# Attention block with a routed feed-forward on one core: banks of the turns, order of the maxima products, reciprocals and the last DMAs

## The chip, the cores and the metric

One NeuronCore of one Trainium2 chip runs the whole program; the other cores are idle. The metric is device time in microseconds (us) of one execution, the median over several runs. Engines are called PE (TensorE matmul; PEld its weight loads), DVE (VectorE), ACT (ScalarE), POOL (GpSimd) and SP (SyncE, which here only issues DMAs). Each runs its own queue in order and waits on semaphores.

## The reference

```python
x = x + tanh(g_xattn) * attention(layernorm(x), ctx)      # 8 x 256 tokens of 128
x = x + tanh(g_ffn)   * ffn(layernorm(x))

# attention: 16 heads of 64, keys and values of 256 context tokens and 128 memory slots
q = queries @ wq + bq ; k = [ctx @ wk + bk ; mk] ; v = [ctx @ wv + bv ; mv]
out = softmax(q k^T / 8) v @ wo + bo

# ffn: softmax over 8 experts, best 2, their weights normalised and times 2.5
y = sum_e combine[t, e] * (silu(x wg_e) * (x wu_e)) wd_e  # 176 hidden each
y = y + (silu(x sg) * (x su)) sd                          # shared, 352 hidden
```

Most products are made in a split precision: an operand is a high part and a low part, and three products stand for one.

## The kernel before

The 2048 tokens are four **blocks** of 512 (two sequences each). Attention runs over 32 **pairs** of heads (8 per block), numbered n = 0 to 31 through all blocks; four pairs share one output projection. The feed-forward runs over 56 chunks of 128 hidden columns (14 per block), and starts when the last pair ends.

The order of work on every engine is written out as a table of numbers. In `PE_TURN`, `ACT_TURN`, `DVE_TURN`, `POOL_TURN` and `SP_TURN` each letter is a kind of step and has an entry (every, at): step i is due at every x i + at, in units of one pair. The feed-forward's steps (f and a letter) are due at F0 + 0.222 x position. `FIRST_`, `LAST_` and `LATE_` tables give single steps another due time, and `last=` adds steps. The function `turns` sorts all of it, and each engine issues its steps in that order, each behind the waits that its function writes. So within an engine nothing overtakes.

The steps that matter here, with the line of the kernel before:

- **M** (four per pair, PE L604): scores of a quarter of the queries, only for their maxima; DVE L1089 takes the maximum of each. `T` on DVE (L1098 to L1104) turns the pair's maxima, and `N` on SP (L479, four DMAs) brings them as rows into `shift`.
- **S** (three per pair, PE L626, L620, L642; called S0, S1, S2): the scores again, transposed, with the maxima subtracted by L620, which needs N's rows. ACT L887 takes exp of each (E). S0 is over the memory slots, S1 and S2 over the context.
- **A** (three per pair, PE L658, L665): the weighted values, after the exps; ACT L896 copies them out (T on ACT).
- **K, Q, V** (PE L574, L587): projections two pairs ahead. ACT makes the high part (L873, L869), DVE the low part (L1065, L1060) and the values with their bias (L1078).
- **D** on POOL (L1374, L1378): sums the exps over the three key tiles; **P** (PE L679) reduces two pairs of those sums to the denominators. **R** on DVE (L1114, eight pieces of 64 columns per four pairs) inverts them, **B** on SP (L469, two DMAs per pair) broadcasts them to `r_bc`, **C** on POOL (L1384) multiplies, **H** on ACT (L901) and **B** on POOL (L1388) split the result, and **O** (PE L691) projects.
- Turns of the token blocks, once per block: **c** (context), **x** (normalised tokens), **Z** (attention's result), **L** (the normalised sum; ACT L920 copies it last), and **G** (router logits).
- At the end of attention: `wd` on SP (L484 to L489, ten DMAs) loads the down weights, `sel` on SP (L496) the selector, which ACT L953 converts. fG, fU, fD on PE are gate, up and down products; `fL` on ACT is silu (L960), `fA` and `fB` split the hidden (ACT L968, POOL L1423).

**Banks.** PSUM has eight banks: three doubles (0 and 1, 2 and 3, 4 and 5), `bank_o` (6) and `bank_s` (7). `take_single` and `take_double` make a step wait until the step before it on the same bank has been read. S0 and S2 use the first double, S1 the third; M uses the second double three times and then the third. K and Q use the halves of the third. The turns and O use bank 3, the second half of the second double:

```python
S_DOUBLE, M_DOUBLE = (0, 2, 0), (1, 1, 1, 2)
```

In a **period** PE issues A of pair n, K and Q of n + 2, a turn or O if one is due, V, and then S of n + 1 interleaved with M of n + 2. In 20 of the periods (`SHORT`: n mod 8 in 2, 3, 4, 6, 7 for the M) S0 comes ahead of the first M on PE, and V ahead of the first maximum on DVE; in the others it is the other way round.

## Time and profile before

| | us |
|---|---|
| median of 3 runs (518.35, 520.84, 520.2) | 520.2 |
| profiled execution, its own time | 517.47 |
| its span, first to last instruction | 515.7 |
| PE busy in it | 482.9 |
| DVE, POOL, ACT busy | 367.3, 355.5, 274.8 |
| mean granted PE clock | 0.996 |

The sum of the prediction is made against the profiled execution. Its time is 1.8 us over its span, and 2.7 us below the median of the runs. Attention takes the first 376 us of the span, the feed-forward the rest.

How to read it: a row of the timeline has the start and the length in us, engine, line, operation, the tiles out<-in, the shapes and the number of merged instructions; in brackets stands how long the engine was idle before it and what released it. Ends of matmuls are modelled, so a short wait of PE often shows as a later start only. In the timeline of SP a row is the issue of DMAs, not their transfer.

### The profile page before, as it was taken

The page shows a single profiled execution, that of the slowest core. Times are in us where ns is not written, and L with a number is a line of the kernel's source. Part 1 is how long each engine was busy: PE and PEld are TensorE (multiplying, and loading weights), DVE is VectorE, ACT ScalarE, POOL GpSimd, SP SyncE. Part 2 cuts the span into 40 slices and gives each one's busy share as a digit, 9 for nine tenths or more (in the row PEclk, how much of TensorE's full clock was granted, in tenths as well). Part 3 has the DMA queues.
Part 4 walks back from the last instruction along what each step waited for, and adds up shares of the span by engine and source line. Part 5 has one row for each costly group of instructions (what it writes and reads, how often), then busy time and mean ns, then how long its engine had stood idle before and what let it go on. Part 6 is the DMA issues. An engine that isn't in the chain of part 4 may idle for free.

```text
span 515.7 us, 9397 instructions
## 1 busy us (share of the span) xinstructions
PE 482.9 (94%) x3339; PEld 332.3 (64%) x3339; DVE 367.3 (71%) x726; ACT 274.8 (53%) x397; POOL 355.5 (69%) x280
## 2 busy tenths in 40 slices
PE   7799999999899999999899999998879999999997
PEld 3465666566566566666666666655447777787885
DVE  3766587667567867758977778898639669668763
ACT  3464545544463554656256456644375584465653
POOL 4354656984697599478749966934699797765663
PEclk9999999999999999999999999999999999999999
DMA  8500002300500320050423005002600510000000
GB/s 288 166 2 3 2 2 42 43 1 2 84 2 1 45 40 2 9 76 2 141 43 42 2 1 83 2 2 39 115 5 2 72 25 6 3 20 1 0 23 21
DMA packets 22079, 18.80 MB, mean 36 GB/s; under 512 B 5784, under 2 KB 17168, under 8 KB 22032
## 3 DMA queue, kind: packets, MB, share of 16 engines
q1 hardware_dynamic: 20832, 16.08, 17.3%
q10 hardware_dynamic: 1200, 2.12, 1.2%
q8 instruction: 27, 0.44, 0.4%
q14 instruction: 20, 0.16, 0.1%
HBM read 8.62 MB, written 1.05 MB: 19 GB/s over the span
## 4 chain that ended last, share of the span: by engine, by line
PE 55%; DVE 23%; issue 7%; SPq 6%; ACT 4%; DMA 3%; POOL 1%; DVEq 0%; POOLq 0%; ACTq 0%
PE double L732 10%; PE bank_o L665 8%; DVE double L1089 7%; PE double L604 6%; PE double L574 6%; PE bank_o L756 5%; PE bank_o L658 4%; PE double L642 4%; SPq L469 2%; PE double L620 2%; PE double L691 2%; PE bank_s L679 2%; SPq L479 2%; PE double L626 2%; DVE qk L1065 2%
## 5 line engine op out<-in xcount | busy, mean ns | idle before, releaser
L1089 DVE TENSOR_REDUCE double<-double 128x2 f32<-128x768 f32 x124 | 116.6, 963 | 34.8 <-PE double L604 34.2
L887 ACT ACTIVATE probs<-double 128x1024 f32<-128x1024 f32 x96 | 97.3, 1026 | 68.3 <-PE double L620 46.2
L1374 POOL TENSOR_TENSOR psum_keys<-probs 128x1024 f32<-128x1024 f32 x32 | 77.4, 2418 | 50.2 <-ACT probs L887 28.3
L1378 POOL TENSOR_TENSOR psum_keys<-psum_keys,probs 128x1024 f32<-128x1024 f32 x32 | 77.0, 2407 | 4.6
L1423 POOL TENSOR_TENSOR qk<-ffn_work,qk 128x512 fp32r<-128x512 f32 x42 | 55.1, 1314 | 23.6 <-ACT qk L968 23.3
L642 PE MATMUL double<-qk 64*128 64x256 f32 x768 | 69.8, 313 | 0.0
L665 PE MATMUL bank_o<-probs,v_sb 128*64 128x256 f32 x512 | 60.9, 379 | 2.3 <-ACT probs L887 2.3
L1384 POOL TENSOR_TENSOR o_raw<-o_raw,r_bc 128x512 f32<-128x512 f32 x24 | 30.6, 1283 | 42.5 <-DMA r_bc<-recip 42.5
L665 PEld LDWEIGHTS bank_o<-probs,v_sb 128*64 128x64 f32 x512 | 36.7, 137 | 34.7 <-issue 15.1
L642 PEld LDWEIGHTS double<-qk 64*128 64x128 f32 x768 | 57.4, 191 | 1.9
L604 PE MATMUL double<-qk 64*128 64x384 f32 x256 | 48.1, 408 | 10.3 <-DVE double L1089 1.5
L732 PE MATMUL double<-xT,wqk 128*128 128x512 f32 x192 | 54.4, 398 | 1.4 <-ACT ffn_work L960 1.0
L1065 DVE SCALAR_TENSOR_TENSOR qk<-double,bk,qk 128x512 fp32r<-128x512 f32 x32 | 23.7, 741 | 42.0 <-ACT qk L873 42.0
L1232 DVE TENSOR_TENSOR ffn_work<-double,ffn_work 128x512 f32<-128x512 f32 x42 | 28.6, 684 | 31.2 <-ACT ffn_work L960 17.8
L960 ACT ACTIVATE ffn_work<-double 128x512 f32<-128x512 f32 x56 | 33.2, 595 | 29.9 <-PE double L732 29.7
L756 PE MATMUL bank_o<-qk,wvs 128*128 128x512 f32 x112 | 44.1, 399 | 0.9 <-POOL qk L1423 0.9
L896 ACT ACTIVATE o_raw<-bank_o 128x512 f32<-128x512 f32 x24 | 14.4, 600 | 56.5 <-PE bank_o L665 56.5
L620 PE MATMUL double<-shift,top_row 64*128 64x512 bf16 x192 | 36.3, 390 | 7.8 <-DMA shift<-nmax_t 4.0
L732 PEld LDWEIGHTS double<-xT,wqk 128*128 128x128 f32 x192 | 35.5, 188 | 11.2 <-DVE ffn_work L1232 1.8
L732 PE MATMUL double<-xT,cT 128*128 128x512 f32 x144 | 41.0, 393 | 0.0
L604 PEld LDWEIGHTS double<-qk 64*128 64x128 f32 x256 | 22.7, 186 | 24.0 <-DVE double L1089 13.2
L658 PE MATMUL bank_o<-probs,mem_v 128*64 128x512 f32 x128 | 34.5, 618 | 0.0
(177 smaller groups left out, 882.3 us busy)
## 6 DMA issues: line engine op xcount, KB each, us to landing
r_bc<-recip SPq DMA_DIRECT2D x64, 128.0 KB, 3.6
shift<-nmax_t SPq DMA_DIRECT2D x128, 1.0 KB
x_tok<-in_x SPq DMA_DIRECT2D x4, 256.0 KB, 5.0
ffn_work<-in_ctx SPq DMA_DIRECT2D x4, 256.0 KB, 8.1
out<-ffn_work SPq DMA_DIRECT2D x3, 256.0 KB, 2.2
ffn_work<-in_L_ffn_w_gate SPq DMA_DIRECT2D x1, 704.0 KB, 4.4
ffn_work<-in_L_ffn_w_up SPq DMA_DIRECT2D x1, 704.0 KB, 5.9
bv_room<-in_L_ffn_w_down SPq DMA_DIRECT2D x8, 88.0 KB, 3.4
```

What stands on the lines that cost most here:

```text
L604: ins = nc.tensor.matmul(bank[:, hh, 0:T], q_of(gp, 0)[rows, c * P:(c + 1) * P], k_high(gp)[rows, at:at + T], start=True, stop=True)
L620: ins = nc.tensor.matmul(bank[:, hh, :], top_row[heads[hh], :], shift[heads[hh], gp % 2, :], start=start, stop=stop)
L642: ins = nc.tensor.matmul(bank[:, hh, cols], keys[rows, :], q_of(gp, qs)[rows, cols], start=False, stop=(bb == BB - 1 and k == 2))
L658: ins = nc.tensor.matmul(bank_o[hh * DK:(hh + 1) * DK, :], mem_v[:, h * DK:(h + 1) * DK], probs[:, 0, hh, :], start=True, stop=False)
L665: ins = nc.tensor.matmul(bank_o[hh * DK:(hh + 1) * DK, cols], v_sb[:, g % 2, 2 * bb + j - 1, at:at + DK], probs[:, j, hh, cols], start=Fal ...
L732: ins = nc.tensor.matmul(bank, gate_up(w, ws, chunk(n)), xT[:, xs, block(n // NJ)], start=(k == 0), stop=(k == 2))
L756: ins = nc.tensor.matmul(bank_d[:, :], wd_parts[wpart][:, chunk(n), :], hid_parts[:, n % RING, hs, :], start=(n % NJ == 0 and k == 0), sto ...
L887: nc.scalar.activation(probs[:, j, :, :], double_of("S", n)[:, :, :], ACT.Exp).then_inc(att["exped"], 1)
L1089: nc.vector.tensor_reduce(nmax_of(gp)[:, c:c + CH + 1:CH], double_of("M", n)[:, :, 0:T], axis=AX.X, op=ALU.max, negate=True).then_inc(att[ ...
L1374: nc.gpsimd.tensor_tensor(total, probs[:, 0], probs[:, 1], ALU.add).then_inc(att["summed1"], 1)
L1378: nc.gpsimd.tensor_tensor(total, total, probs[:, 2], ALU.add).then_inc(att["summed"], 1)
L1423: nc.gpsimd.tensor_tensor(hid_parts[:, n % RING, 1, :], hid[n % RING], hid_parts[:, n % RING, 0, :].bitcast(F32), ALU.subtract).then_inc(f ...
```

## The change

Five edits, all of them to the tables:

```diff
-SHORT = [n for n in range(2, PAIRS) if n % NPAIR in (2, 3, 4, 6, 7)]
-LAST_PE = {**{("M", CH * n): n - 0.95 for n in SHORT}, ("Z", NBLK - 2): PAIRS - 1.36, ...
+LAST_PE = {("Z", NBLK - 2): PAIRS - 1.36, ...
-LAST_DVE = {**{("V", n): n - 1.04 for n in SHORT}, ("X", NBLK - 2): PAIRS - 1.3, ...
+LAST_DVE = {("X", NBLK - 2): PAIRS - 1.3, ...
-        SINGLE = {"c": 3, "x": 3, "Z": 3, "L": 3, "G": 3, "O": 3, "V": 6, ..., ("V", 0): 4, ("V", 1): 5, ...
+        SINGLE = {"c": 1, "x": 1, "Z": 1, "L": 1, "G": 1, "O": 1, "V": 6, ..., ("V", 0): 5, ("V", 1): 4, ("Z", NBLK - 2): 3, ...
-            "R": [(4, 4.6), (4, 4.62), (4, 4.64), (4, 4.81), (4, 4.82), (4, 5.6), (4, 5.62), (4, 5.64)], "Y": [(8, 12.8)],
+            "R": [(4, 4.6), (4, 4.61), (4, 4.62), (4, 4.63), (4, 5.6), (4, 5.61), (4, 5.62), (4, 5.63)], "Y": [(8, 12.8)],
-        ... last=[(20.7, "gu", 0), (PAIRS - 1.8, "wd", 0), (PAIRS - 0.9, "sel", 0)]):          # SP
+        ... last=[(20.7, "gu", 0), (PAIRS - 1.43, "wd", 0), (PAIRS - 1.42, "sel", 0)]):
-LATE_ACT = {("T", PAIRS - 1): 1.2, ("fL", 0): 1.25, ("H", PAIRS - 6): 0.9, ...
+LATE_ACT = {("T", PAIRS - 1): 1.2, ("fL", 0): 1.15, ("H", PAIRS - 6): 1.4, ...
-        ... + [(F0 + 0.1, "sel", 0)]):                                                         # ACT
+        ... + [(F0 + 0.5, "sel", 0)]):
```

1. In all periods the first M now comes ahead of S0 on PE, and the first maximum ahead of V on DVE.
2. The turns, the logits and O take bank 1, half of the first double, in place of bank 3 (Z of the third block stays on bank 3). V of pairs 0 and 1 swap their banks.
3. The eight reciprocals of four pairs come as four and four (behind T of two pairs), in place of three, two and three.
4. On SP the rows of the last pair go ahead of the down weights; the selector follows these at once, ahead of the next broadcasts.
5. On ACT the selector's conversion moves from ahead of the last exp to behind H of pair 27 and the first part of the down weights; the first silu goes ahead of the last copy of A, and H of pair 26 behind the second silu.

No instruction is added or removed. The changed kernel's lines are two lower than the same lines before.

**PE, the first periods with both orders** (the projections of pair 2, then S of pair 1 with M of pair 2). Before:

```order
L574 MATMUL double<-cT,wqk 128x512 x3
L574 MATMUL double<-xT,wqk 128x512 x3
L587 MATMUL bank_o<-wvs,cT 128x256 x6
L626 MATMUL double<-qk,mem_k 128x512 x6
L620 MATMUL double<-shift,top_row 128x512 x2
L604 MATMUL double<-qk 128x384 x2
L620 MATMUL double<-shift,top_row 128x512 x2
L642 MATMUL double<-qk 128x256 x12
L604 MATMUL double<-qk 128x384 x2
L620 MATMUL double<-shift,top_row 128x512 x2
```

and now:

```order
L572 MATMUL double<-cT,wqk 128x512 x3
L572 MATMUL double<-xT,wqk 128x512 x3
L585 MATMUL bank_o<-wvs,cT 128x256 x6
L602 MATMUL double<-qk 128x384 x2
L624 MATMUL double<-qk,mem_k 128x512 x6
L618 MATMUL double<-shift,top_row 128x512 x4
L640 MATMUL double<-qk 128x256 x12
L602 MATMUL double<-qk 128x384 x2
L618 MATMUL double<-shift,top_row 128x512 x2
```

The first M (128x384) has moved from behind S0 (its memory products and the two less-maxima products) to ahead of it, so S0 and S1 are now neighbours. The same happens in 20 periods.

**DVE, the period in which pair 6 is projected** (behind the maxima of pair 5). Before:

```order
L1100 TENSOR_TENSOR nmax<-double,nmax 128x2x4
L1104 STREAM_TRANSPOSE nmax_t<-nmax 128x32
L1114 RECIPROCAL recip<-bank_s 128x64 x2
L1012 BN_STATS ln_stat<-x_tok 128x6 x4
L1016 BN_AGGR ln_mv<-ln_stat 128x2 x4
L1114 RECIPROCAL recip<-bank_s 128x64
L1065 SCALAR_TENSOR_TENSOR qk<-double,bk,qk 128x512
L1114 RECIPROCAL recip<-bank_s 128x64 x2
L1060 SCALAR_TENSOR_TENSOR qk<-double,bq,qk 128x512
L1078 TENSOR_TENSOR v_sb<-bank_o,bv_room 128x512
L1089 TENSOR_REDUCE double<-double 128x2 x4
```

and now:

```order
L1098 TENSOR_TENSOR nmax<-double,nmax 128x2x4
L1102 STREAM_TRANSPOSE nmax_t<-nmax 128x32
L1112 RECIPROCAL recip<-bank_s 128x64 x3
L1010 BN_STATS ln_stat<-x_tok 128x6 x4
L1014 BN_AGGR ln_mv<-ln_stat 128x2 x4
L1112 RECIPROCAL recip<-bank_s 128x64
L1063 SCALAR_TENSOR_TENSOR qk<-double,bk,qk 128x512
L1058 SCALAR_TENSOR_TENSOR qk<-double,bq,qk 128x512
L1087 TENSOR_REDUCE double<-double 128x2
L1076 TENSOR_TENSOR v_sb<-bank_o,bv_room 128x512
```

The two reciprocals that stood between the low parts of K and Q are gone from there, one of them to the batch ahead, the other to the next period; and the values' bias (the first row with v_sb) now follows the first maximum.

**SP, around the rows of the last pair.** Before:

```order
L469 DMA r_bc<-recip 64x1x512 x4
L484 DMA bv_room<-in_L_ffn_sw_down 128x2x128
L487 DMA bv_room<-in_L_ffn_sw_down 96x128
L489 DMA bv_room<-in_L_ffn_w_down 16x11x128 x8
L479 DMA shift<-nmax_t 4x4x32 x4
L469 DMA r_bc<-recip 64x1x512 x4
L496 DMA y_half<-in_selector 128x8x16
L469 DMA r_bc<-recip 64x1x512 x8
```

and now:

```order
L467 DMA r_bc<-recip 64x1x512 x4
L477 DMA shift<-nmax_t 4x4x32 x4
L482 DMA bv_room<-in_L_ffn_sw_down 128x2x128
L485 DMA bv_room<-in_L_ffn_sw_down 96x128
L487 DMA bv_room<-in_L_ffn_w_down 16x11x128 x8
L494 DMA y_half<-in_selector 128x8x16
L467 DMA r_bc<-recip 64x1x512 x12
```

The last four row DMAs are out from behind the ten of bv_room, which now stand ahead of the four r_bc DMAs of pairs 26 and 27; so does the selector, which stood behind them.

**ACT, from the last pair's exps on.** Before:

```order
L887 ACTIVATE probs<-double 128x1024 x2
L953 ACTIVATE v_sb<-y_half 128x128
L887 ACTIVATE probs<-double 128x1024
L901 ACTIVATE oT<-o_raw 128x512
L896 ACTIVATE spare<-bank_o 128x512
L960 ACT_TABLE_LOAD
L960 ACTIVATE ffn_work<-double 128x512 x2
L968 ACTIVATE qk<-ffn_work 128x512
L901 ACTIVATE oT<-o_raw 128x512
L947 ACTIVATE wvs<-bv_room 128x384
L960 ACTIVATE ffn_work<-double 128x512
```

and now:

```order
L885 ACTIVATE probs<-double 128x1024 x3
L958 ACT_TABLE_LOAD
L958 ACTIVATE ffn_work<-double 128x512
L894 ACTIVATE spare<-bank_o 128x512
L958 ACTIVATE ffn_work<-double 128x512
L899 ACTIVATE oT<-o_raw 128x512
L966 ACTIVATE qk<-ffn_work 128x512
L899 ACTIVATE oT<-o_raw 128x512
L945 ACTIVATE wvs<-bv_room 128x384
L951 ACTIVATE v_sb<-y_half 128x128
L958 ACTIVATE ffn_work<-double 128x512
```

The selector (v_sb<-y_half) has left the exps; and an oT<-o_raw (H of pair 26) still stands ahead of the first hidden split (qk<-ffn_work).

## Rows read from the trace of the kernel before

**Rows 1.** Waits of the whole span: us in total, times, longest.
```profile
PEld double L604 <- DVE double L1089: 13.2, 38, 0.5
...
PE double L620 <- DMA shift<-nmax_t: 4.0, 3, 2.2
...
PE double L620 <- DVE qk L1060: 3.4, 4, 1.1
...
PE double L604 <- DVE cT L1030: 1.2, 3, 0.4
```

**Rows 2.** Timeline of PE, a period with S0 ahead of the first M.
```profile
38.60 1.08 PE L658 MATMUL bank_o<-probs,mem_v 128*64 128x512 f32 x4
...
44.58 0.45 PE L604 MATMUL double<-qk 64*128 64x384 f32 x2
...
46.09 0.44 PE L604 MATMUL double<-qk 64*128 64x384 f32 x2
...
49.14 1.08 PE L658 MATMUL bank_o<-probs,mem_v 128*64 128x512 f32 x4
```

**Rows 3.** Timeline of PE, a period with the first M ahead.
```profile
189.54 1.08 PE L658 MATMUL bank_o<-probs,mem_v 128*64 128x512 f32 x4
...
194.76 0.44 PE L604 MATMUL double<-qk 64*128 64x384 f32 x2
...
196.86 0.37 PE L604 MATMUL double<-qk 64*128 64x384 f32 x2
...
199.83 1.08 PE L658 MATMUL bank_o<-probs,mem_v 128*64 128x512 f32 x4
```

**Rows 4.** The page's costliest groups: the maximum on DVE.
```profile
L1089 DVE TENSOR_REDUCE double<-double 128x2 f32<-128x768 f32 x124 | 116.6, 963 | 34.8 <-PE double L604 34.2
```

**Rows 5.** Timeline of DVE, reciprocals ahead of Q's low part.
```profile
344.48 0.96 DVE L1114 RECIPROCAL recip<-bank_s 128x64 f32<-128x64 f32 x2
```

**Rows 6.** Timeline of all engines, the period with turn L.
```profile
218.00 0.60 ACT L920 ACTIVATE x2ln<-double 128x512 f32<-128x512 f32 x1 [0.28 <-DVE xT L1146]
...
218.85 0.44 PE L604 MATMUL double<-qk 64*128 64x384 f32 x2
```

**Rows 7.** Timeline of DVE, the end of the last T.
```profile
362.73 0.21 DVE L1104 STREAM_TRANSPOSE nmax_t<-nmax 128x32 bf16<-128x32 bf16 x1
```

**Rows 8.** Timeline of SP, issues around the last rows.
```profile
358.82 0.74 SPq L484 DMA_DIRECT2D bv_room<-in_L_ffn_sw_down  x1
...
366.00 2.32 SPq L479 DMA_DIRECT2D shift<-nmax_t  x4
368.42 2.95 SPq L469 DMA_DIRECT2D r_bc<-recip  x4
```

**Rows 9.** Timeline of PE, from the last S0 into the feed-forward.
```profile
369.42 0.61 PE L620 MATMUL double<-shift,top_row 64*128 64x512 bf16 x4 [2.19 <-DMA shift<-nmax_t]
...
376.16 1.08 PE L665 MATMUL bank_o<-probs,v_sb 128*64 128x256 f32 x8 [2.27 <-ACT probs L887]
...
382.47 1.06 PE L679 MATMUL bank_s<-psum_keys,ones_half 128*32 128x512 f32 x8
...
390.84 0.47 PE L756 MATMUL bank_o<-qk,wvs 128*128 128x512 f32 x1 [0.69 <-POOL qk L1423]
```

**Rows 10.** Timeline of ACT, the selector's conversion.
```profile
374.89 0.31 ACT L953 ACTIVATE v_sb<-y_half 128x128 bf16<-128x128 f32 x1 [3.10 <-DMA y_half<-in_selector]
```

**Rows 11.** Timeline of POOL, from C of pair 26 on.
```profile
372.85 1.27 POOL L1384 TENSOR_TENSOR o_raw<-o_raw,r_bc 128x512 f32<-128x512 f32 x1 [4.24 <-DMA r_bc<-recip]
...
379.75 2.40 POOL L1378 TENSOR_TENSOR psum_keys<-psum_keys,probs 128x1024 f32<-128x1024 f32 x1
```

**Rows 12.** Stretches of 1 us: length, busy of PE, PEld, DVE, ACT, POOL, clock, DMA.
```profile
255.00:256.00 1.00, 0.04 (x3) 0.07 (x4) 1.00 (x3) 0.00 (x0) 1.00 (x2) 0.99 0.34 115
256.00:257.00 1.00, 1.00 (x9) 0.94 (x11) 1.00 (x2) 0.00 (x0) 1.00 (x3) 0.50 0.00 0
...
259.00:260.00 1.00, 1.00 (x14) 0.76 (x10) 0.23 (x2) 0.23 (x1) 1.00 (x1) 0.81 0.00 0
```

12 lines of the change are left out of this document (6 added, 6 removed).

## The prediction

> **What bounds the kernel now.** I read the waits of the whole span first, then the timeline of PE period by period, then SP, ACT and POOL where attention ends. PE is busy for 482.9 of 515.7 us (the table above), so what it issues in order sets the time, and only its waits can be won. The longest in sum is its weight load waiting for a maximum: 13.2 us in 38 waits, none over 0.5 [rows 1]. So it is a habit of every period. Rows 2 and 3 show which: two periods with the same work (a P in each, no turn). With S0 ahead of the first M, the second M starts 1.51 us after the first (46.09 less 44.58), and a maximum takes 0.96 [rows 2, 4]: the matmuls of M (0.45), its maximum and the handover are the whole distance, and S1 between them is too short to cover it. With the first M ahead, S0 and S1 both stand between and the distance is 2.10 [rows 3]; the wait is gone there. The whole period is 10.54 against 10.29 [rows 2, 3].
>
> At the end of attention PE stands still for larger pieces. S0 of the last pair waits 2.19 for the row DMAs, the last part of A waits 2.27 for its exp [rows 9]. The first has its reason on SP: T ends at 362.94 [rows 7], but the four row DMAs are issued at 366.00, behind ten DMAs of the down weights that started at 358.82 [rows 8]. The second has its reason on ACT, which sat 3.10 in front of the selector before it could do the last exp [rows 10].
>
> **The change part by part.** Signs are for the time; minus is faster.
>
> *First M ahead of S0, in 20 periods.* The difference of the two periods is 0.25, so 20 x 0.25 = **-5.0**. The bias of V on DVE now comes one maximum (0.96) later; nobody needs it before the next A, 5 us behind the M (194.76 to 199.83).
>
> *Turns on bank 1.* Now S0, not the first M, waits for a turn to be read. With c the first M waited 0.4 in each of three periods [rows 1]. S0 stands 0.25 behind that M, so it meets the same release with 0.2 less to wait: 3 x 0.2 = **-0.6**. For x, G and O PE has more work between the turn and S0 than their reader takes; 0. For L it has not: ACT reads the bank last in 218.00 to 218.60, and the first M starts at 218.85, when S0 had run already [rows 6]. Now S0 can't start before 218.85. From the first M to the period's end take 4.56 with S0 done (44.58 to 49.14 [rows 2]); from S0 on, with M done, 4.8 (194.76 to 199.83 less the 0.25 of the M [rows 3]). So such a period gets 0.25 longer where I counted 0.25 shorter, in two periods (L of the first two blocks; the others lie in the feed-forward): **+1.0**. The swap of V of pairs 0 and 1 touches the start alone: V of pair 0 waits for Q of pair 1 in place of its K, one low part (0.7) sooner, but DVE's own queue is then behind; I take 0, and -0.6 as the end.
>
> *Reciprocals.* Four times PE waited for Q's low part, 3.4 us in all, longest 1.1 [rows 1]; two reciprocals of 0.96 together stood ahead of it [rows 5]. Now they don't. In the period of pair 6 the wait goes, and 0.7 with it beyond what is counted above. In the two later ones with an O, DVE is late anyway by the router's steps, and one reciprocal more now stands ahead of K: I take 0.4 for one of them, 0 for the other. In the last (pair 31) four instead of three stand ahead of both K and Q: 0.5 later, which eats the 0.25 counted. Together **-0.9**. The broadcasts wait for the fourth reciprocal, but SP issues rows (2.3 [rows 8]) in front of them, longer than 4 x 0.48; 0.
>
> *Periods in which the rows come late.* In one period of four, SP has four broadcasts ahead of the rows, two of which wait for POOL. The wait for rows is 4.0 in 3 [rows 1]; 1.8 of it lies in such periods. That chain does not get shorter, so some of the 0.25s come back as longer waits; on the other side the M now ahead covers a part. By adding up the periods one by one I get **-0.3** (from +0.5 to -1).
>
> So attention up to the last T gives -5.8. 20 of the 38 waits for maxima are 6.9 of the 13.2, which with the rest makes -8 the one end; -3, half of it, is the other.
>
> *The last rows first, and what now stands behind.* The rows are issued at 362.97 in place of 366.00; the 2.19 goes. The selector leaves the last exp; the 2.27 goes. That brings PE to P of the last two pairs 4.5 us earlier, and the early silu keeps it moving. But P waits for POOL's last sum (D63), which ended at 382.15 [rows 11], right ahead of P at 382.47 [rows 9]. POOL's queue there is C of pair 26, C of pair 27, a small step, D62, D63, and it is tight: C 26 started at 372.85, the moment its broadcast had landed [rows 11]. That broadcast was issued at 368.42 [rows 8]. Now SP issues ahead of it the rows (2.4), the ten DMAs (366.00 less 358.82, 7.2) and the selector (0.7, as one of the ten): 362.97 + 10.3 = 373.3, which is 4.8 later than 368.42; 0.1 of it are gaps counted twice, so 4.7. C, D62, D63 and P move by as much. PE has nothing that may pass P, so the 4.5 it won and these 4.7 make a hole of some 9 us ahead of P, and P comes 4.7 later than before. ACT too is held: H of pair 26 stands ahead of the first hidden split and needs that C. Behind P, POOL's splits still set the pace (PE waited 0.69 for one at 390.84 [rows 9]), so the delay goes on whole: **+4.7**. From below: if the ten issues went as fast as the shorter ones, 0.5 each, +2.5; from above, +6.
>
> *The clock.* After PE was idle for most of 254 to 256 (0.04 us of work in the last of these, at 0.99), the granted clock fell to 0.50, 1.2 GHz of 2.4, for 3.4 us (0.50 to 259, then 0.81) [rows 12]. So it will behind a hole of 9 us: 3.4 us at half lose 1.7, of which the 0.69 are covered: **+0.9** (0 to 2.7). The Trainium skill has the rule (TensorE: Matmul & The Clock Gate, "The HAM clock gate"): activity releases the throttle, and an idle PE gets the lower clock back. By that rule the fall after the long hole is certain; the trace agrees, with 0.50 after a shorter one.
>
> Sum: -5.0 - 0.6 + 1.0 - 0.9 - 0.3 + 4.7 + 0.9 = **-0.2 us**. Against the profiled execution's 517.5 that is 517.3; the median of the runs is 2.7 higher, so against it 520.2 - 0.2 = **520.0 us**.
>
> **Rivals.**
>
> *A, the tail costs nothing: faster.* The broadcasts of pairs 26 and 27 would not hold PE (the ten DMAs issue fast, or P's wait is met otherwise). Then the tail gives -4.5 in place of +5.6: 520.2 - 5.8 - 4.5 = 509.9. For it: two clear holes are removed by name. Against it: the orders of POOL and PE are the same as before, and POOL had 0.3 us of slack there. Half-way cases lie at 511 to 516. Chance 0.22.
>
> *B, the broadcast also lands later: slower.* POOL took up C 4.4 us after the issue, with a queue that held only small rows. Now ten weight transfers and the selector in 64-byte pieces are ahead of it. If half of the 7.2 us of their issue is added to its landing, P comes 3.6 later still: 520.0 + 3.6 = 523.6. It decides from 2.8 of added delay upwards (520.0 + 2.8 is 0.5% above 520.2). Against it: the rows, issued right behind the ten DMAs before, landed at once. The Trainium skill (DMA: Bandwidth & Descriptors, "Queues, rings and completion order") says that descriptors of a ring are consumed in order, so work ahead does delay; this trace shows it little. Chance 0.14.
>
> *C, the order of M gives little:* the periods would be held by the chain T, rows, S0, and S0 behind M comes later. Then attention gives 2 in place of 5.8: 523.8. Against it: the period of rows 3 has that chain too and is 0.25 shorter. Chance 0.09.
>
> **How the numbers follow.** My forecast has 0.55; its own range is 517 to 522.5. 0.5% is 2.6 us, about what a measurement of this kernel can tell from no change. Faster by more: A, and a tenth of the forecast's: 0.28. Slower by more: most of B and C: 0.20. The rest, 0.52, is the same. The range takes in the forecast with the bounds of its terms, B and C and the half-way cases of A: 511 to 524.
>
> **What would show it.** Right: no first M behind S0 and the wait of L604's loads for maxima down from 13 us to about 7; no wait of the last S0 for rows; C of pair 26 more than 13 us behind the last T (9.9 now); a hole of 8 to 12 us in PE ahead of L679's last use, and a clock near 0.5 for some us behind it. Wrong: P of the last pairs reached without a hole; or periods that did not become shorter.

## The result, and the profile after

The changed kernel took 526.47 us, the median of 4 runs (525.13 to 527.88); the kernel before, beside it, 519.59 us (518.35 to 520.84, 4 runs). The ratio is 1.0142 (in brackets, here and below, its 95% interval: [1.0095, 1.0189]): 6.9 us slower, above the range of the forecast (511 to 524).

| us | before | after |
|---|---|---|
| span of the profiled execution | 515.7 | 523.3 |
| PE busy | 482.9 | 485.1 |
| DVE, POOL, ACT busy | 367.3, 355.5, 274.8 | 371.9, 354.3, 272.7 |
| mean granted PE clock | 0.996 | 0.980 |

Where the time went, from the starts of steps on PE in the two traces (fD2 and fD13 are the third and the fourteenth down product of the feed-forward):

| stretch on PE | before | after | difference |
|---|---|---|---|
| A of pair 0 to A of pair 26 | 285.94 | 280.68 | -5.3 |
| A of pair 26 to A of pair 30 | 46.52 | 51.55 | +5.0 |
| A of pair 30 to fD2 | 29.31 | 34.33 | +5.0 |
| fD2 to fD13 | 28.64 | 31.68 | +3.0 |
| what is before and behind these | 125.27 | 125.10 | -0.2 |

A period is named here, and in the expectations but for one place, by the pair whose A opens it. The prediction's "period of pair 6" and "(pair 31)" name it by the pair whose M it holds; they are opened by A of pair 4 and of pair 29. Line numbers of the changed kernel are those of before less 2.

**What went as foreseen.** First, PE's period of A of pair 1 with its first M now ahead of S0, from the timeline of the changed kernel, to be read beside [rows 2]:

```profile
38.28 1.08 PE L656 MATMUL bank_o<-probs,mem_v 128*64 128x512 f32 x4
...
43.50 0.44 PE L602 MATMUL double<-qk 64*128 64x384 f32 x2
...
45.60 0.36 PE L602 MATMUL double<-qk 64*128 64x384 f32 x2
...
48.56 0.65 PE L656 MATMUL bank_o<-probs,mem_v 128*64 128x512 f32 x2
```

The distance of the two M is 2.10, the period 10.28 where it was 10.54. The same in the groups by line, where what ended the idle time stands last:

```profile
L602 PEld LDWEIGHTS double<-qk 64*128 64x128 f32 x256 | 23.6, 189 | 16.5 <-issue 11.0 <-DVE double L1087 1.3 <-DVE bank_o L1087 0.4
```

The weight load of M waits 1.3 us for maxima in the whole span; it was 13.2 [rows 1], and I had foreseen about 7.

**What took it back in the attention.** The period of A of pair 26 grew from 10.76 to 14.54 us. Here is DVE in it, and under it POOL, in the kernel before:

```profile
316.36 3.03 DVE L1213 TENSOR_TENSOR cT<-ffn_work,cT 128x512 fp32r<-128x512 f32 x2
319.31 0.41 DVE L1213 TENSOR_TENSOR wqk<-ffn_work,wqk 128x256 fp32r<-128x256 f32 x1
...
316.32 2.92 POOL L1374 TENSOR_TENSOR psum_keys<-probs 128x1024 f32<-128x1024 f32 x1
319.38 2.60 POOL L1378 TENSOR_TENSOR psum_keys<-psum_keys,probs 128x1024 f32<-128x1024 f32 x1
```

and DVE, POOL and PE in the changed one:

```profile
311.01 5.27 DVE L1211 TENSOR_TENSOR cT<-ffn_work,cT 128x512 fp32r<-128x512 f32 x2
316.20 1.48 DVE L1211 TENSOR_TENSOR wqk<-ffn_work,wqk 128x256 fp32r<-128x256 f32 x1
...
310.96 2.37 POOL L1372 TENSOR_TENSOR psum_keys<-probs 128x1024 f32<-128x1024 f32 x1
313.48 2.65 POOL L1376 TENSOR_TENSOR psum_keys<-psum_keys,probs 128x1024 f32<-128x1024 f32 x1
316.09 2.71 POOL L1382 TENSOR_TENSOR spare<-spare,r_bc 128x512 f32<-128x512 f32 x2
...
318.72 1.48 PE L624 MATMUL double<-qk,mem_k 64*128 64x512 f32 x6 [2.50 <-DVE route_work L1166]
```

L1211 (the `gu` step) makes the low parts of the second group of expert weights: three subtractions of 512, 128 and 256 columns, both operands in SBUF. From start to end they take 3.36 us before and 6.67 us after. In the changed kernel each of them begins inside a POOL instruction and ends 0.2 to 0.6 us behind its end, and the next begins inside the following one. The router's steps behind them are late, and S0, which since the change shares bank 1 with the turn G, waits 2.50 us. Behind it PE runs at a lower clock (length, busy of PE, PEld, DVE, ACT, POOL, granted clock, DMA):

```profile
318.00:321.00 3.00, 2.28 (x12) 1.32 (x14) 2.75 (x6) 0.54 (x2) 3.00 (x3) 0.66 0.00 0
321.00:324.00 3.00, 2.88 (x34) 2.45 (x30) 0.97 (x1) 2.17 (x3) 1.00 (x3) 0.77 0.00 0
```

The period of A of pair 29 grew from 11.94 to 13.52 in the same manner: L1211's third group took 3.07 us (2.51 before), four reciprocals and not three stood behind it, S1 waited 1.88 us for Q's low part, and 356 to 359 ran at a clock of 0.58.

```profile
350.02 3.07 DVE L1211 TENSOR_TENSOR wqk<-ffn_work,wqk 128x384 fp32r<-128x384 f32 x2
353.01 1.78 DVE L1112 RECIPROCAL recip<-bank_s 128x64 f32<-128x64 f32 x4
...
356.17 0.39 PE L618 MATMUL double<-shift,top_row 64*128 64x512 bf16 x2 [1.88 <-DVE qk L1058]
```

**The end of the attention** went as foreseen. SP's issues around the last rows, then POOL, then PE, to be read beside [rows 8, 9, 11]:

```profile
362.65 2.31 SPq L477 DMA_DIRECT2D shift<-nmax_t  x4
365.00 0.45 SPq L482 DMA_DIRECT2D bv_room<-in_L_ffn_sw_down  x1
365.49 0.46 SPq L485 DMA_DIRECT2D bv_room<-in_L_ffn_sw_down  x1
365.99 5.15 SPq L487 DMA_DIRECT2D bv_room<-in_L_ffn_w_down  x8
371.19 0.62 SPq L494 DMA_DIRECT2D y_half<-in_selector  x1
371.91 2.88 SPq L467 DMA_DIRECT2D r_bc<-recip  x4
...
376.49 1.26 POOL L1382 TENSOR_TENSOR o_raw<-o_raw,r_bc 128x512 f32<-128x512 f32 x1 [8.76 <-DMA r_bc<-recip]
...
385.79 1.94 PE L677 MATMUL bank_s<-psum_keys,ones_half 128*32 128x512 f32 x8 [9.77 <-POOL psum_keys L1376]
```

C of pair 26 starts 13.9 us behind the end of the last T (362.62; 9.9 before). PE waits 9.77 us ahead of P, and P itself takes 1.94 us, not 1.06: the clock behind the hole is at half.

```profile
385.00:388.00 3.00, 2.21 (x9) 0.55 (x10) 0.00 (x0) 0.00 (x0) 3.00 (x3) 0.50 0.00 0
388.00:391.00 3.00, 3.00 (x9) 2.03 (x9) 0.76 (x2) 0.38 (x1) 3.00 (x4) 0.56 0.00 0
```

Not all of this belongs to the order of the issues. Five other kernels have the same order on SP (e1, e7, e8, e9 and e14 below). There the eight loads that took 5.15 us to issue took 3.78 to 3.95, so the broadcast was issued 7.9 to 8.1 us behind the last T and not 9.3, and P came 21.8 to 21.9 behind it and not 23.2. In e8:

```profile
363.18 3.78 SPq L487 DMA_DIRECT2D bv_room<-in_L_ffn_w_down  x8
```

**In the feed-forward** 3 us more went, of which nothing stood in the prediction. DVE, POOL and PE at the place where it shows:

```profile
405.20 1.25 DVE L1257 TENSOR_TENSOR spare<-spare,v_sb 128x32 f32<-128x32 f32 x1
...
404.93 1.47 POOL L1421 TENSOR_TENSOR qk<-ffn_work,qk 128x512 fp32r<-128x512 f32 x1 [0.35 <-ACT qk L966]
...
407.52 1.52 PE L730 MATMUL double<-xT,wqk 128*128 128x512 f32 x3 [1.89 <-DVE ffn_work L1230]
```

A subtraction of 32 columns lasts until POOL's split ends at 406.40. It took 0.18 us in the kernel before.

### The profile page after: what moved, and what is told of

Its sections match the earlier page's. It is cut to its first block, busy times and chain, and to the rows that moved or that the text cites. A ratio compares the mean times of both kernels' runs of the same rounds, so it can differ in the third digit from the quotient of the medians.

```text
span 523.3 us, 9397 instructions
## 1 busy us (share of the span) xinstructions
PE 485.1 (93%) x3339; PEld 337.0 (64%) x3339; DVE 371.9 (71%) x726; ACT 272.7 (52%) x397; POOL 354.3 (68%) x280
## 4 chain that ended last, share of the span: by engine, by line
PE 61%; DVE 17%; issue 6%; SPq 6%; DMA 4%; POOL 3%; ACT 2%; DVEq 0%; POOLq 0%; ACTq 0%
PE double L730 10%; PE double L640 7%; PE bank_o L663 6%; PE double L572 6%; PE double L602 5%; PE bank_o L754 5%; PE double L618 4%; PE bank_o L656 4%; PE double L624 3%; DMA r_bc<-recip 3%; SPq L477 3%; DVE double L1087 3%; PE bank_o L585 2%; PE double L689 2%; SPq L467 2%
## 5 line engine op out<-in xcount | busy, mean ns | idle before, releaser
L1087 DVE TENSOR_REDUCE double<-double 128x2 f32<-128x768 f32 x124 | 116.4, 961 | 33.1 <-PE double L602 32.8
L885 ACT ACTIVATE probs<-double 128x1024 f32<-128x1024 f32 x96 | 95.6, 1026 | 67.5 <-PE double L618 54.9
L1421 POOL TENSOR_TENSOR qk<-ffn_work,qk 128x512 fp32r<-128x512 f32 x42 | 54.5, 1300 | 27.9 <-ACT qk L966 27.6
L640 PEld LDWEIGHTS double<-qk 64*128 64x128 f32 x768 | 57.9, 193 | 3.6 <-issue 0.3
L1382 POOL TENSOR_TENSOR o_raw<-o_raw,r_bc 128x512 f32<-128x512 f32 x24 | 30.6, 1279 | 43.4 <-DMA r_bc<-recip 43.4
L730 PE MATMUL double<-xT,wqk 128*128 128x512 f32 x192 | 55.5, 406 | 2.2 <-DVE ffn_work L1230 1.9
L663 PEld LDWEIGHTS bank_o<-probs,v_sb 128*64 128x64 f32 x512 | 36.7, 137 | 32.2 <-issue 17.7
L1230 DVE TENSOR_TENSOR ffn_work<-double,ffn_work 128x512 f32<-128x512 f32 x42 | 28.7, 684 | 31.9 <-ACT ffn_work L958 16.4
L602 PE MATMUL double<-qk 64*128 64x384 f32 x256 | 45.7, 385 | 5.3 <-ACT qk L867 1.4
L730 PE MATMUL double<-xT,cT 128*128 128x512 f32 x144 | 42.1, 401 | 0.0
L618 PE MATMUL double<-shift,top_row 64*128 64x512 bf16 x192 | 33.9, 391 | 5.3 <-DMA shift<-nmax_t 2.1
L624 PE MATMUL double<-qk,mem_k 64*128 64x512 f32 x192 | 30.2, 413 | 5.2 <-DVE route_work L1166 2.5
```

The costliest lines, as they stand in the source:

```text
L602: ins = nc.tensor.matmul(bank[:, hh, 0:T], q_of(gp, 0)[rows, c * P:(c + 1) * P], k_high(gp)[rows, at:at + T], start=True, stop=True)
L618: ins = nc.tensor.matmul(bank[:, hh, :], top_row[heads[hh], :], shift[heads[hh], gp % 2, :], start=start, stop=stop)
L640: ins = nc.tensor.matmul(bank[:, hh, cols], keys[rows, :], q_of(gp, qs)[rows, cols], start=False, stop=(bb == BB - 1 and k == 2))
L663: ins = nc.tensor.matmul(bank_o[hh * DK:(hh + 1) * DK, cols], v_sb[:, g % 2, 2 * bb + j - 1, at:at + DK], probs[:, j, hh, cols], start=Fal ...
L730: ins = nc.tensor.matmul(bank, gate_up(w, ws, chunk(n)), xT[:, xs, block(n // NJ)], start=(k == 0), stop=(k == 2))
L885: nc.scalar.activation(probs[:, j, :, :], double_of("S", n)[:, :, :], ACT.Exp).then_inc(att["exped"], 1)
```

## The experiments

Theory 1 at the start was the prediction's own account of the end, with a piece to be found for the attention. After the first four runs it became: **a DVE instruction with two operands in SBUF that meets a running POOL instruction is held until that one has ended**. The kernel before ran beside each group of kernels, and the ratios are against it. The table gives the main stretches of each profiled execution (us), from start to start on PE, and the median of the runs; the text below takes them from here.

| kernel | A 0 to A 20 | of A 26 | of A 29 | A 30 to fD2 | fD2 to fD13 | median |
|---|---|---|---|---|---|---|
| before | 215.8 | 10.76 | 11.94 | 29.3 | 28.6 | 519.6 |
| changed | 211.9 | 14.54 | 13.52 | 34.3 | 31.7 | 526.5 |
| e1 | 215.8 | 10.53 | 11.92 | 32.8 | 30.3 | 525.2 |
| e2 | 211.9 | 14.43 | 13.47 | 29.0 | 28.6 | 519.5 |
| e3 | 212.0 | 14.35 | 13.49 | 26.8 | 28.2 | 516.5 |
| e4 | 213.5 | 12.87 | 11.95 | 29.0 | 28.6 | 519.1 |
| e6 | 212.5 | 14.21 | 11.94 | 29.1 | 28.7 | 518.5 |
| e7 | 212.5 | 14.41 | 11.94 | 32.8 | 30.4 | 524.0 |
| e8 | 212.0 | 10.25 | 13.50 | 32.1 | 30.6 | 520.7 |
| e9 | 211.8 | 10.26 | 10.75 | 32.2 | 27.9 | 516.3 |
| e10, e16 | 211.8, 211.9 | 10.25, 10.24 | 10.76, 10.76 | 26.8, 26.3 | 28.2, 28.6 | 509.2, 510.7 |
| e11 | 215.7 | 10.41 | 10.75 | 27.8 | 28.7 | 518.1 |
| e12 | 211.9 | 10.24 | 10.74 | 29.3 | 28.7 | 513.7 |
| e14 | 211.7 | 14.32 | 13.49 | 32.1 | 29.3 | 524.3 |
| e15 | 211.9 | 10.25 | 10.75 | 26.4 | 28.7 | 516.3 |

### The two halves of the change: e1, e2

e1 is the kernel before with edits 4 and 5 alone, e2 the changed kernel with them taken back:

```diff
-last=[(20.7, "gu", 0), (PAIRS - 1.8, "wd", 0), (PAIRS - 0.9, "sel", 0)]
+last=[(20.7, "gu", 0), (PAIRS - 1.43, "wd", 0), (PAIRS - 1.42, "sel", 0)]
...
-LATE_ACT = {("T", PAIRS - 1): 1.2, ("fL", 0): 1.25, ("H", PAIRS - 6): 0.9,
+LATE_ACT = {("T", PAIRS - 1): 1.2, ("fL", 0): 1.15, ("H", PAIRS - 6): 1.4,
...
-[(F0 + 0.1, "sel", 0)]
+[(F0 + 0.5, "sel", 0)]
```

> The kernel before with only the end changed: last rows ahead of the down weights and the selector, and the selector's conversion and the silu moved on ACT. Theory 1 (the broadcasts of pairs 26 and 27 are held by eleven DMAs, and P of the last pairs by them): C of pair 26 about 14 us behind the end of the last T, a hole of 9 to 10 us in PE ahead of P, the clock at half behind it; +5.0 us on the kernel before, 524.6. Rival (the loss of the change lies in attention alone, the end gains the two holes of 2.2 and 2.3): 515.

> The changed kernel with SP's and ACT's end as before (order of M, banks and reciprocals changed). Theory 1: the periods gain some 5 us up to pair 26, of which the low part of the gate weights on DVE takes back 3 to 4 there, so the last A starts about 0.3 before where it did; feed-forward as before; 519.3, within 1% of the kernel before. Rival (the end costs nothing): 526.

Measured: e1 525.19 us (4 runs), ratio 1.01 [1.0048, 1.0152]; e2 519.52 us (10 runs), 0.9992 [0.9953, 1.0031]. The two halves add up within the noise: the end costs 5.8 of the 6.9 us, the attention gives nothing in sum. It gives 3.9 us up to A of pair 20 (3.7 to 4.1 in every kernel here that has edits 1 to 3), and loses it again in the periods of A of pairs 26 and 29.

### The broadcasts ahead of the weights: e3

```diff
-(PAIRS - 1.43, "wd", 0), (PAIRS - 1.42, "sel", 0)
+(PAIRS - 1.385, "wd", 0), (PAIRS - 1.38, "sel", 0)
```

SP then issues the last rows, the broadcasts of pairs 26 and 27, and only then the weights and the selector.

> The changed kernel, but on SP the broadcasts of pairs 26 and 27 go right behind the last rows, ahead of the down weights and the selector. Theory 1: C of pair 26 some 7 us behind the last T, P of the last pairs without a long hole, 8 us off the changed kernel: 518.5. Rival (P is held by something else, as the last exps or H on ACT): less than 3 us off, over 523.

Measured: 516.53 us (10 runs), 0.9926 [0.9895, 0.9958]. The hole ahead of P shrank to 2.9 us, and the stretch from A of pair 30 to fD2 fell from 34.3 to 26.8, below the 29.3 of the kernel before. So the two holes were worth removing; what cost was the broadcasts' new place. This one change of place makes the changed kernel faster than the one before.

### The order alone, and with the banks: e4, e6

e4 is the kernel before with `SHORT` and its entries in `LAST_PE` and `LAST_DVE` taken out (edit 1), e6 the same with the new `SINGLE` (edit 2).

> The kernel before with only the first M ahead of S0 on PE and ahead of V on DVE. Theory 1: 0.25 in each plain period, -5 by pair 26, and whatever the meeting of DVE's low parts of weights with POOL's sums makes of it there: 515 to 519. Rival (the new order itself costs the periods at 26 to 29, as S0 comes later): 521 or more, with waits of S0 for rows.

> The kernel before with the order of M and V (edit 1) and the banks (edit 2) of the change; old reciprocals, old end. Theory 1: the periods of the turns L are 11.4 us as in the changed kernel and not 11.8 as with the order alone, that of pair 4 stays 9.7 (reciprocals), that of pair 26 is 13 to 14.5 since the low parts of the weights are held, that of pair 29 11.9; total 518.5 (517 to 520), 0.6 us below the order alone. Theory 2 (it is the turn G on its new bank, whose reader on VectorE stands behind the low parts, that makes the period of pair 26 long beyond the held work itself): that period is 1 us or more longer than with the order alone (12.87), and the total is no better than the order alone, 519.1 or more.

Measured: e4 519.13 us, 1.0 [0.9971, 1.0029]; e6 518.5 us, 0.9978 [0.9935, 1.0021] (10 runs each). The two can't be told apart by their medians; their traces can. The banks are worth 1.0 us up to A of pair 20: a period with c or x falls from 11.02 to 10.81, one with L from 11.86 to 11.40. In the period of A of pair 26 e6 is 1.3 us longer than e4 (14.21 for 12.87). But that is not the wait. With the turn G on bank 3 it is the first M that waits for the router's late step, with S0 behind it, and in e4 it waits longer than S0 does in e6 (2.79 for 2.37):

```profile
320.92 0.45 PE L604 MATMUL double<-qk 64*128 64x384 f32 x2 [2.79 <-DVE route_work L1168]
```

The wait ends 8.8 us into the period in e4 and 8.9 in e6. What differs is the clock behind it: 1.00 from 321 to 325 in e4, 0.66 and 0.77 from 322 to 328 in e6. All six profiled executions in which S0 had this wait (2.36 to 2.50 us: the changed kernel, e2, e3, e6, e7, e14) lost the clock, the one in which M had it did not. Whether the bank did that or chance, one trace of e4 can't show. So theory 2 of e6 is not borne out as it was meant: the late step of VectorE makes either bank wait.

### The low parts moved: e8, e9

The changed kernel with other due times (PAIRS less the number) for the steps `gu`, first ScalarE's high parts, then VectorE's low parts:

```diff
-enumerate((9.5, 5.5, 3.1, 1.5))
+enumerate((9.5, 6.05, 3.1, 1.5))
...
-enumerate((9.4, 5.4, 2.44, 1.4))
+enumerate((9.4, 5.85, 2.44, 1.4))
```

This is e8; in e9 VectorE's third number, 2.44, becomes 2.36 as well.

> The changed kernel, with one piece of work of ScalarE and VectorE moved a period earlier: the high and low parts of the second group of expert weights (ScalarE L937, VectorE L1211, three instructions) now stand ahead of the maxima M1 of pair 27, where POOL has nothing to do for 5 us, and not behind the turn T27, where POOL adds up probabilities. Theory 1 (a VectorE instruction with two operands in SBUF that begins while a POOL instruction runs is held until that one ends, and this stretched the three from about 1.4 us of work to 6.67 us): the three take 1.3 to 2.2 us in their new place, the period of pair 26 goes from 14.54 us back to 10.2 to 10.8, the one before it grows from 11.38 to at most 12.2, and the total comes 3 to 4 us below the changed kernel: 522.9 (521.5 to 524.0). Theory 2 (the wait of 2.5 us in the period of pair 26 comes from the turn G on its new bank or from the router's steps, whatever stands behind T27): that period stays above 13 us and the total within 1 us of 526.5.

> As the run before, and the third group's low parts (VectorE L1211, two instructions) behind the four reciprocals of the last group instead of ahead of them, so that they begin after POOL's second sum of pair 29 has ended. Theory 1: the first of the two no longer takes 2.3 us but 0.5, both together 1.1 to 1.3, Q31's low part is done some 1.7 us earlier, the period of pair 29 goes from 13.5 us to 11.9 or less, and the total is 1.5 us below the run before: 521.4 (520.0 to 522.8). Theory 2 (that period is long since four reciprocals stand ahead of K31 and Q31 and not three): the order of the two kinds changes nothing, the period stays at 13.0 or more and the total equals the run before within 0.7 us.

Measured: e8 520.73 us, 1.0037 [1.0006, 1.0069]; e9 516.32 us, 0.9909 [0.9868, 0.9949] (10 runs each). The same three subtractions in e8, and the POOL instruction that comes next:

```profile
307.60 0.69 DVE L1076 TENSOR_TENSOR v_sb<-bank_o,bv_room 128x512 f32<-128x512 f32 x1
308.20 0.89 DVE L1211 TENSOR_TENSOR cT<-ffn_work,cT 128x512 fp32r<-128x512 f32 x2
309.00 0.42 DVE L1211 TENSOR_TENSOR wqk<-ffn_work,wqk 128x256 fp32r<-128x256 f32 x1
...
309.84 1.29 POOL L1382 TENSOR_TENSOR o_raw<-o_raw,r_bc 128x512 f32<-128x512 f32 x1 [5.25 <-DMA r_bc<-recip]
```

They take 1.23 us in all where POOL is idle, against 6.67. The period of A of pair 26 falls to 10.25 and the one before it grows by 0.16. Theory 2 of e8 is out: G stands on bank 1 as in the changed kernel, and nothing waits for it. In e9 the third group's two take 1.41 us behind the reciprocals:

```profile
349.77 1.75 DVE L1112 RECIPROCAL recip<-bank_s 128x64 f32<-128x64 f32 x4
351.44 1.41 DVE L1211 TENSOR_TENSOR wqk<-ffn_work,wqk 128x384 fp32r<-128x384 f32 x2
...
353.43 0.73 DVE L1058 SCALAR_TENSOR_TENSOR qk<-double,bq,qk 128x512 fp32r<-128x512 f32 x1
```

The period falls from 13.50 to 10.75. I had expected 11.9: Q's low part ends 1.6 us earlier, about as worked out (1.7), but the slow clock behind the long wait goes too. Both totals came out 2 to 3 us better than expected, e8 at 5.7 below the changed kernel for 3.5, e9 at 4.4 below e8 for 1.5. In the traces 2.3 us of e8's gain lie between A of pair 30 and fD2 (32.1 for 34.3), where nothing was moved. It isn't the edit: e14, whose edit lies behind fD2, has 32.1 too, with 14.32 in the period of A of pair 26. It is the 1.3 us on SP shown above, 0.4 ahead of the last T and 0.4 behind P: differences between executions. So a part of e8's 5.7 need not be the move's; what is the move's by the trace is the 4.1 of the two periods (14.54 to 10.25, and 0.16 back). In e9 2.6 of the gain lies between fD2 and fD13, where L1257 took 0.18 us and not 1.26 as in e8.

### The old reciprocals: e7

The changed kernel with edit 3 taken back.

> The changed kernel with the old places of the reciprocals (three behind T, two behind K, three a pair later, instead of four and four). Theory 1 (the prediction's step 3, 0.9 us in all, most of it in the period of pair 6 and in the O periods; and in the period of pair 29 one reciprocal less ahead of K31 and Q31): 526.5 + 0.9 - 0.4 = 527.0, within 526.0 to 528.0; the period of pair 29 13.1 where it was 13.5, that of pair 6 9.9 where it was 9.3. Theory 2 (the fourth reciprocal ahead of K31 is what made the period of pair 29 long): that period comes back to 11.9 and the total to 525.3 or less.

Measured: 524.01 us (4 runs), 1.0112 [1.0059, 1.0166]. Below the changed kernel, where theory 1 had it above. The period of A of pair 4 is 9.68 for 9.28, as expected; but that of A of pair 29 is 11.94, as theory 2 said. So edit 3 gave 0.4 us and took 1.6. It is not the reciprocal itself (0.45 us): in e9 all four stand ahead of Q and the period is 10.75. With the fourth, the wait of S1 becomes 1.88 and the clock falls to 0.58 for 3 us; without it the wait is 1.45 and the clock stays at 1.00. At this place the same happened in every trace: in five with a wait of 1.88 to 1.91 the clock fell (the changed kernel, e2, e3, e8, e14), in three with 1.45 to 1.49 it did not (e4, e6, e7). By the trace edit 3 thus costs 1.2 us in sum; the rest of the 2.5 between the medians lies behind A of pair 30 (32.8 and 30.4 for 34.3 and 31.7), where e7 looks like e1 and e8.

### Both moves with the new end: e10, again as e16

e9 with the SP order of e3.

> As the run before, and on SP the two broadcasts of reciprocals (pairs 26 and 27) right behind the last rows, ahead of the down weights. If the gains in the attention and at its end are independent, as theory 1 has it (the hole ahead of the last key sums P came from those two broadcasts alone and cost 9 to 10 us less what the old order cost), the total is the sum: the run with the broadcasts first (516.5) less 5.0 = 511.5 (509.5 to 513.5), 1.5 per cent below the kernel before. Theory 2 (what the attention gains is waited for again at the end, since the last transfers land by their own time): 515 or more.

> The fastest version so far once more, word for word, as the partner of the run before on the same chip: 509.2 (507.0 to 511.0). The period of pair 20 is 13.9 or 15.1 us.

Measured: e10 509.15 us (4 runs), 0.9802 [0.9752, 0.9851]; e16, the same kernel, 510.7 us (4 runs), 0.9851 [0.9809, 0.9894]. POOL and PE at the end of the attention in e16:

```profile
363.58 1.27 POOL L1382 TENSOR_TENSOR o_raw<-o_raw,r_bc 128x512 f32<-128x512 f32 x1 [1.41 <-DMA r_bc<-recip]
...
372.96 1.06 PE L677 MATMUL bank_s<-psum_keys,ones_half 128*32 128x512 f32 x8 [2.87 <-POOL psum_keys L1376]
```

POOL waits 1.41 for the broadcast, not 8.76, and P has its full clock. This is the fastest version, faster than both kernels. The expectation (511.5, at least 509.5) was met by e16 and just passed by e10. That was in part luck, as it was made before e9's own gain was known. Against the changed kernel e9 gives 10.2 us and e3 9.9; together they give 15.8 to 17.3, 3 to 4 less than the sum of 20. In the stretches one sees why: up to A of pair 30 e10 has all that e9 gives, from there to fD2 about all that e3 gives, but the 3.5 to 3.8 us from fD2 to fD13 are in both and can be won only once.

### The moves without the change, and the change without its end: e11, e12

e11 is the kernel before with the two moves of e9, e12 the changed kernel without edits 4 and 5 and with the moves.

> The kernel before, with nothing of the change, but with the two moves of low parts (the second group's high and low parts ahead of M1 of pair 27, the third group's low parts behind the last group's reciprocals). It gives the worth of the moves without the change. In the kernel before the first of them was held 3.36 us in all and shut out by luck of its phase. Theory 1: the period of pair 26 goes from 10.76 to 10.5, that of pair 29 from 11.94 to about 10.9, total 519.5 - 1.3 = 518.2 (516.8 to 519.6). Theory 2 (the moves are worth as much here as in the changed kernel, 10 us, so the collision has nothing to do with the change): 512 or less.

> The changed kernel without its fourth and fifth edit (SP's and ScalarE's order at the end as before), and with the two moves. Beside the run of the kernel before with the moves it gives what the order of M, the banks and the reciprocals are worth when no low part of a weight meets POOL's sums. Theory 1 (the prediction's sum for the attention, 5.8 us, was right for everything that it counted): the two runs differ by 5 to 7 us, this one at 512.2 (510.5 to 514.0). Theory 2 (the order of M gives little, rival C): they differ by less than 2.5 us.

Measured: e11 518.07 us (10 runs), 0.9969 [0.9933, 1.0005]; e12 513.67 us (4 runs), 0.9896 [0.982, 0.9972]. This is the test of the prediction's sum for the attention. From A of pair 0 to A of pair 30, e11 takes 330.65 us and e12 324.86: -5.8, the prediction's figure, of which 0.7 is a matter of the clock in the period of A of pair 20 (below); without it 5.1, so that the agreement to a tenth is luck. With the old SP order 1.5 of it is waited for again at the end (27.8 against 29.3 to fD2), and the medians differ by 4.4, less than the 5 to 7 of the expectation. The moves are worth 1 us to the kernel before and 6 to e2: they undo what the change brought on.

### One instruction of the routing: e14

```diff
-**{("fF", SPLITS + k): 6.7 + 0.9 * k for k in range(SPLITS)}
+**{("fF", SPLITS + k): (6.7, 7.6, 8.5, 10.05, 10.3)[k] for k in range(SPLITS)}
```

> The changed kernel with one 128x32 instruction of the routing (VectorE L1257, the fourth step of the second block's fetch) moved behind fH9 and fN6. Theory 1 (held by POOL's fB8): it takes 0.18 us there instead of 1.25, fH9 comes 1.1 us earlier, TensorE's wait ahead of fU11 falls from 1.89 to 0.8 us, and the stretch from fD2 to fD7 from 13.3 to about 12.0 us; total 525.3 (524.3 to 526.3). Theory 2 (VectorE is behind there by the work that piled up in the 9.8 us hole, and this instruction is only part of the pile): the wait stays over 1.5 us and the total within 0.5 us of 526.5.

Measured: 524.26 us (10 runs), 1.008 [1.005, 1.0109]. DVE and PE:

```profile
408.89 0.18 DVE L1257 TENSOR_TENSOR spare<-spare,v_sb 128x32 f32<-128x32 f32 x1
...
408.24 0.96 PE L730 MATMUL double<-xT,wqk 128*128 128x512 f32 x3 [0.69 <-DVE ffn_work L1230]
```

0.18 us, PE's wait 0.69 for 1.89, fD2 to fD7 12.0 for 13.3. The median is 2.2 us lower where 1.2 were expected. In the trace the clock from 400 to 420 is at 1.00 (0.88 and 0.94 in the changed kernel), and fD7 to fD13 is 1.1 shorter too. That second part can't be put down to the instruction: in e1, e7 and e8 it was held as in the changed kernel and PE waited 1.85 to 1.92, but the clock stayed at 1.00, and fD2 to fD13 took 30.3 to 30.6. Against these e14's 29.3 gives the 1.2.

### The router's steps moved, twice: e13, e15

The fastest version (e10) with the same nine instructions of the router (the last two H steps of a block) at other places. e13 puts them behind V in the first two blocks, e15 in the first block alone, one pair later (23.15 and 23.16). The diff is e13's:

```diff
-LAST_DVE = {("X", NBLK - 2): PAIRS - 1.3,
+LAST_DVE = {("H", 4): 22.15, ("H", 5): 22.16, ("H", 10): 29.15, ("H", 11): 29.16, ("X", NBLK - 2): PAIRS - 1.3,
```

> The fastest version so far (509.15: moved low parts, broadcasts first), with the last two router steps H of the first two blocks moved from behind the turn T, where POOL's sums hold them (CAST 1.29 us and the pair of TENSOR_TENSORs 2.28 to 2.40 us instead of 0.2 and 0.4), to a place behind V where POOL does nothing. Theory 1: those steps take 1.3 us in all instead of 4.3, the wait of 1.5 us ahead of S0 in the period of pair 20 goes, that period falls from 13.9 to 15.2 us to 12.2 to 12.5, that of pair 28 from 12.83 to 12.2 to 12.5; total 2.5 us less, 506.7 (505.0 to 508.3). Theory 2 (S0 waits in the O period for the reciprocals and the three additions behind the turn, not for the router): the periods stay within 0.3 us and the total at 509.

> The fastest version (moved low parts, broadcasts first) with the last two router steps of the first block moved from behind the turn of pair 21 to behind V of the pair after next but one, where POOL has 1 us without a sum. Theory 1: the period of pair 20 falls to 12.15 us (it was 13.9 in some and 15.1 us in other executions), nothing else moves, total 2 to 2.5 us below the run beside it without the move: 507.0. Theory 2 (what the attention gains there is waited for again at its end, behind the last broadcasts): less than 0.8 us.

Measured: e13 510.68 us (6 runs), 0.9813 [0.9748, 0.9877], which can't be told from e10, where 2.5 us less were expected; e15 516.27 us (10 runs), 0.9954 [0.9926, 0.9981], 5.6 slower than e16 beside it. The period of A of pair 20 fell to 12.15 in both, as theory 1 had it (15.2 and 15.0 in e10 and e16). That of A of pair 28, though, stayed at 12.91: there the router wasn't the reason. And e15 is a plain miss, with a lesson. DVE in e13, where POOL is idle:

```profile
263.69 0.16 DVE L1186 CAST route_work<-route_work 128x8 f32<-128x8 uint32 x1
...
263.94 0.17 DVE L1189 TENSOR_SCALAR route_work<-route_work 128x4 f32<-128x4 f32 x1
...
264.24 0.28 DVE L1197 TENSOR_TENSOR route_work<-iota_sb,route_work 128x32 f32<-128x32 f32 x2
...
264.67 0.19 DVE L1201 TENSOR_TENSOR route_work<-route_work 128x32 f32<-128x32 f32 x1
```

and in e15, where POOL works without a gap, with PE's wait for the maximum that stands behind them:

```profile
274.74 1.08 DVE L1186 CAST route_work<-route_work 128x8 f32<-128x8 uint32 x1
...
275.92 1.14 DVE L1189 TENSOR_SCALAR route_work<-route_work 128x4 f32<-128x4 f32 x1
...
277.19 2.34 DVE L1197 TENSOR_TENSOR route_work<-iota_sb,route_work 128x32 f32<-128x32 f32 x2
...
279.69 2.38 DVE L1201 TENSOR_TENSOR route_work<-route_work 128x32 f32<-128x32 f32 x1
...
283.22 1.01 PE L602 MATMUL double<-qk 64*128 64x384 f32 x4 [6.60 <-DVE double L1087]
```

The nine take 1.4 us in the one and 7.6 in the other (263.69 to 265.08, 274.74 to 282.29). I had read "1 us without a sum" from the timeline of another kernel; POOL's C and B fill that place too, and they hold DVE as its sums do. The period of A of pair 22 went from 10.3 to 17.3. This measures the disputed cost nearly by itself: the nine are the same, and stand behind V in both; what differs beside them is what POOL does. (e13 is left out of the table: its profiled execution took 515.4 us, 4.7 above its median, with P at a clock of 0.50 and L1257 held for 1.26 us, though its order there is that of e10, where it took 0.18.)

## Why the prediction was wrong

**The step that failed** is "So attention up to the last T gives -5.8". Measured: -0.3 (A of pair 30 at 361.21 for 361.53). The terms that it had were right when taken together. The first M ahead of S0 gives 0.22 to 0.26 in a plain period, where 0.25 stood. The period of M of pair 6 went from 10.23 to 9.28, the 0.95 of the text (0.25 and 0.7), with 0.4 of it due to the reciprocals. The turns c gave 0.22 where 0.2 stood, L cost 0.15 and not 0.25. Up to A of pair 26 the kernel was 5.3 us ahead (order 3.2, banks 1.4, reciprocals 0.7, by e4, e6 and e7; 1.3 of it is the period of A of pair 20, in part by its clock), and e11 and e12 give the -5.8. What failed was to take this for the whole. "For x, G and O PE has more work between the turn and S0 than their reader takes; 0" did not hold for G: three subtractions ahead of G's reader became 3.3 us longer, S0 waited 2.50 for that reader, and with the slow clock behind it this made +3.8 (e8 takes all of it back). What tipped it is small: DVE began 0.04 us behind POOL's sum before and 0.05 after, and before it had the first turn all the same (its first subtraction took 0.65 us and POOL's sum 2.92), after it had not (2.87 and 2.37). The nine traces with the three in their old place agree: where VectorE began 0.02 and 0.04 us behind POOL (e1, before) it went first, where it began 0.05 to 0.51 behind (the changed kernel, e2, e3, e4, e6, e7, e14) it was held. That the start decides is an inference from these; no run moved it alone. The sum had no term for it, and its one-sided bound (-3, "half of it") was no bound: three like subtractions that took 3.36 us there, two of them for 0.65 and 0.41, stood in the trace of before and I did not ask why the middle one, with a quarter of the first one's columns, took 2.46.

**Pair 31** (the period of A of pair 29) stood in the sum with the loss of its 0.25 and became +1.6. The mechanism was named right, the size was not: some 0.4 us of one more reciprocal came on top of a held subtraction (2.33 us for 1.78 before), and with a wait of 1.88 and not 1.45 the clock fell (e7, e9).

**The tail** was forecast at +4.7 with +0.9 for the clock and measured +5.0 from the last T to fD2 (27.9 to 32.9): P came 3.6 later (19.53 to 23.17 behind T), since the broadcast was issued 9.3 us behind T (371.91 less 362.62) and not 10.4, as the ten issues went at 0.6 each; the rest, 1.4, lies behind P, where the clock is at half. In the five other kernels with this order of SP P came 2.3 to 2.4 later than before, near the "+2.5" that the prediction gave from below for faster issues, and the stretch from the last T to fD2 grew by 2.9 to 3.5. The measured change of the medians for the end alone is 5.8 (e1). The broadcast landed as fast behind the weights as before them, 4.6 us from its issue to C's start and 4.4 before [rows 8, 11], so rival B is out. Rival A is out by e1, and e3 shows what it would have been worth. Rival C is out by e12 less e11; the median of e4 alone could not have ruled it out, as it equals the kernel before, but its plain periods are the 0.22 shorter that the chain of the rival would not allow.

**"Behind P ... the delay goes on whole"** held at fD2 and then failed upwards: 3.0 us more, of which one held instruction of 32 columns makes 1.2 us, and the clock behind it about as much again in the changed kernel's trace (e14, and e1, e7, e8 without the fall). The kernels in the table in which L1257 (L1259 where the line numbers are those of before) took 0.18 us in its old place need 27.9 to 28.7 us from fD2 to fD13; the changed kernel, e1, e7 and e8, in which it took 1.25, need 30.3 to 31.7. The other half a microsecond or so is not explained.

So the sum by its own steps: attention -0.3 for -5.8, end +5.0 for +5.6, feed-forward +3.0 for 0; together +7.7 in the span, +6.9 in the medians.

## What to carry to other kernels

Look at every VectorE instruction whose operands all lie in SBUF, and compare its length with that of the same shape elsewhere: where it is several times longer, it is held by GpSimd, and it will be held for longer or shorter whenever anything ahead of it moves by a few hundredths of a microsecond. Put such work where the other engine is idle or where nothing waits behind it, ahead of tuning orders of 0.25 us a period. When DMAs are brought forward in one queue, list what they pass: here ten weight loads passed two broadcasts that the critical sum needed, and swapping those gave 9.9 us.
